# Cross attention on one core: the maximum shift on PE between the two halves of the weighted products

## The chip, the cores and the metric

The kernel runs on one core of a Trainium2 chip. The metric is the device time of one execution in microseconds. The kernel before takes 662.82 us (median of 3 runs, 662.68 to 664.25).

## The reference

One decoder layer on x of shape 4 x 512 x 128 in float32: a self attention with 16 heads of 64, a cross attention with 16 heads of 8 against 154 context tokens, and a gated block of experts, each behind a layer norm without scale and added to x. The change lies in the cross attention and in the layer norm that follows it:

```
x = x + cross(layernorm(x), ctx_1024, ctx_1024)
  energy = einsum('bhqd,bhkd->bhqk', Qh, Kh) * scale
  attn   = softmax(energy, axis=1)          # over the 16 HEADS, not over the keys
  out    = einsum('bhqk,bhkd->bhqd', attn, Vh)
  return out @ Wo.T + Wo_b
x = x + ffn(layernorm(x), ...)              # the expert scores need the layer norm of each batch
```

The softmax runs over heads: for each pair of query and key there are 16 numbers whose maximum is taken off, whose exponentials are summed, and which are divided by the sum.

## The kernel before

The cross attention is cut into 40 units of 64 queries. Units 0 to 7 hold the last 26 keys of all four batches, units 8 to 39 the first 128 keys of one batch after the other (8 units each). A unit's energies are a tile of 128 keys by 16 heads by 64 queries, two PSUM banks. Three such slots (banks 0 to 5) are used in turn (`slot_of`), bank 6 holds the weighted output, and bank 7 everything of the layer norm.

A unit w passes through these steps:

- PE, `energies(w)`, 16 matmuls (64 in the first eight units) into the slot. They wait until ACT's second exponential of unit w - 3, which had the slot before, is done.
- DVE, `max_heads(w)` (L883), the maximum over the heads, tile `xm`.
- PE, `shift_max(w)`, two matmuls of 512 columns with a negative identity that take the maximum off within PSUM. They wait for `x_max`.
- ACT, `exp_first(w)` (L623), tile `xe`. It waits for the shift.
- DVE, `sum_heads(w)` (L892), tile `xsum`.
- ACT, `log_sum(w)` (L631, L632), and POOL, the low part of the logarithm (L428).
- PE, `shift_log(w)`, four matmuls that take the logarithm off: two with its high part, two with its low part.
- ACT, `exp_second(w)` (L642): the weights of the softmax. POOL (L435) makes their low parts.
- PE, `weighted`, the products with the values. Two units make a tile of 128 queries. One call, `weighted(w, quarter)`, makes 4 heads of the tile, 16 matmuls. Iteration w calls it twice (quarter 0 and 1) for a tile whose units are 5 and 6 iterations older. There are weighted products from iteration 13 on.
- DVE, `out_tile` (L913), adds the two parts of a tile, in every other iteration.

Each engine works through its own list, in the order in which the code gives it. On PE iteration w is: energies of unit w, logarithm shift of unit w - 2, the two weighted calls, at most one product in bank 7, and the maximum shift of unit w. On ACT it is: a layer norm step if there is one, first exponential of w - 1, second exponential of w - 2, logarithms of w - 1. On DVE: `out_tile`, a layer norm step if there is one, maximum of w, sum of w - 1.

From iteration 21 on, each batch that is finished passes through the output projection, the addition to x, the layer norm and the expert scores. All of it uses bank 7, one step an iteration. With `since = w - 21`, the position in a group of eight is `since % 8`:

- 0: PE turns the four output tiles (`turn_tiles`, 4 transposes).
- 1: ACT copies them (L648), PE makes the output projection (`out_proj_3`).
- 2: DVE adds it to x (`resid_3`, L897), PE makes the centred x (`centre_3`).
- 3: ACT squares and copies it (`squares_3`, L447 and L448), PE makes the variance (`variance_3`).
- 4: ACT takes logarithm and exponential (L452, L456).
- 5: DVE scales (`norm_3`, L901), PE makes the scores (`expert_scores`, 16 columns a product).
- 6: DVE copies the scores (`keep_scores`, L905).

Groups begin at iterations 21, 29 and 37; the last energies are those of iteration 39. The products in bank 7 have float32 operands, those of the slots 16-bit ones. All matmuls are recorded under line 1064, a helper's; the tiles they write and read tell them apart: `ps<-r` with 96 rows are the energies, `xlog_hi` and `xlog_lo` the logarithm shift, `xv` and `xvl` the weighted products, `xm,minus_ident` the maximum shift, `xoT,xw`, `xT,cst`, `ln_sq,cst` and `proj_sb` the products of bank 7.

Of the kernel before, what the change touches and what calls it, by code (L numbers as in the profile page):

```python
# [53 lines left out]
def decoder(nc, x, ctx_main, ctx_left, wq, wk, wv, wo, bias_qkv, b_o, xwq, xwk, xwv, xwo, xbqk, xbo, xbv,  # L54
            proj, c12, win1, wout1, win2, wout2, bins, consts, out):
    with ExitStack() as stack:
# [212 lines left out]
        def slot_of(w):  # L269
            return ps[:, 2 * (w % 3):2 * (w % 3) + 2, :]  # L270
# [791 lines left out]
        def _(pe):  # L1062
            def mm(o, lhsT, rhs, start, stop):
                return pe.matmul(o, lhsT, rhs, start=start, stop=stop, skip_group_check=True)  # L1064
# [247 lines left out]
            def energies(w):  # L1312
                if w >= UNITS:
                    return
                if w >= 3:
                    pe.wait_ge(x_exp2, w - 2)
                slot = slot_of(w)
                for h in range(XH):
                    cols = slice(64 * (h % 8), 64 * (h % 8) + 64)
                    if w < UL:  # L1320
                        for b in range(B):
                            ks = slice(B * 128 + SLP * b, B * 128 + SLP * b + SLP)
                            last = mm(slot[SLP * b:SLP * b + SLP, h // 8, cols], keys[:, h, ks],
                                      queries[:, h // 4, b * T + 64 * w:b * T + 64 * w + 64], h % 8 == 0, False)
                    else:
                        b, q = divmod(w - UL, 8)
                        last = mm(slot[:, h // 8, cols], keys[:, h, b * 128:(b + 1) * 128],
                                  queries[:, h // 4, b * T + 64 * q:b * T + 64 * q + 64], h % 8 == 0, False)
                last.then_inc(e_done, 1)

            def shift_max(w):
                if w >= UNITS:
                    return
                pe.wait_ge(x_max, w + 1)
                for half in range(2):
                    last = mm(slot_of(w)[:, half, :].rearrange("p (h q) -> p h q", q=64), minus_ident[:, :],
                              xm[:, w % 2, :].unsqueeze(1).broadcast_to([128, 8, 64]), False, False)
                last.then_inc(x_shift, 1)

            def shift_log(w):  # L1340
                if not 0 <= w < UNITS:
                    return
                pe.wait_ge(x_exp, w + 1)
                for part, ready, count in ((xlog_hi, x_log, 2 * w + 1), (xlog_lo, x_lo, w + 1)):
                    pe.wait_ge(ready, count)
                    for half in range(2):
                        o = slot_of(w)[:, half, :].rearrange("p (h q) -> p h q", q=64)
                        last = mm(o, minus_ident16[:, :], part[:, w % 2, :].unsqueeze(1).broadcast_to([128, 8, 64]),
                                  False, part is xlog_lo)
                last.then_inc(x_shift2, 1)  # L1350

            def weighted(w, quarter):

                n, part = divmod(w - UL - 5, 2)
                if not 0 <= n < TILES:
                    return
                b, q = divmod(n, KT)
                if quarter == 0:
                    pe.wait_ge(x_low, 2 * (UL + 2 * n + 1) + part + 1)
                    if n:  # L1360
                        pe.wait_ge(x_out, n)
                s, cols = n % 3, slice(128 * q, 128 * q + 128)
                first = part * XH // 2 + quarter * XH // 4
                for h in range(first, first + XH // 4):
                    base = 256 * (n % 2) + 2 * XD * h
                    both, high = ps[:, 6, base:base + 2 * XD], ps[:, 6, base:base + XD]
                    mm(both, xa_hi[s][:, h, :], xv[:, b, h, :, :], h == 0, False)
                    mm(high, xa_lo[s][:, h, :], xv[:, b, h, 0, :], False, False)
                    mm(both, left_hi[:, h, cols], xvl[:, b, h, :, :], False, False)
                    last = mm(high, left_lo[:, h, cols], xvl[:, b, h, 0, :], False, True)  # L1370
                if part and quarter:
                    last.then_inc(x_pv, 1)

            def turn_tiles(b):
                pe.wait_ge(x_out, 4 * b + 4)
                if b:
                    pe.wait_ge(kept, b)
                for q in range(KT):
                    last = pe.transpose(ps[:, 7, 128 * q:128 * q + 128], xo[:, q, :], ident)
                last.then_inc(x_turned, 1)  # L1380

            def out_proj_3(b):
                pe.wait_ge(x_T, b + 1)
                mm(ps[:, 7, :], xw[:, 1, :], xoT[:, :], True, True).then_inc(x_proj, 1)

            def centre_3(b):
                pe.wait_ge(resid2, b + 1)
                mm(ps[:, 7, :], centre, xT[:, b * T:(b + 1) * T], True, True).then_inc(pe_ln3, 1)

            def variance_3(b):  # L1390
                pe.wait_ge(act_ln3, 4 * b + 2)
                mm(ps[:, 7, :], mean, ln_sq[:, :], True, True).then_inc(pe_ln3, 1)

            def expert_scores(b):
                pe.wait_ge(normed3, b + 1)
                for t in range(KT):
                    last = mm(ps[:, 7, t * E:(t + 1) * E], xn3[:, b, t * 128:(t + 1) * 128],
                              proj_sb[:, :], True, True)
                last.then_inc(scored, 1)

            for w in range(UNITS + 5):
                energies(w)
                shift_log(w - 2)
                weighted(w, 0)
                weighted(w, 1)
                since = w - 2 * UL - 5
                if since >= 0:
                    b = since // 8
                    if since % 8 == 0:
                        turn_tiles(b)  # L1410
                    if since % 8 == 1:
                        out_proj_3(b)
                    if since % 8 == 2:
                        centre_3(b)
                    if since % 8 == 3:
                        variance_3(b)
                    if since % 8 == 5:
                        expert_scores(b)
                shift_max(w)
            turn_tiles(B - 1)  # L1420
            out_proj_3(B - 1)
            centre_3(B - 1)
# [132 lines left out]
```

## Time and profile before

| | |
|---|---|
| median of 3 runs | 662.82 us (662.68 to 664.25) |
| profiled execution | 662.91 us |
| its span | 661.1 us |
| PE busy | 590.2 us (89%) |
| DVE busy | 447.5 us (68%) |
| ACT busy | 371.0 us (56%) |
| POOL busy | 369.2 us (56%) |
| units of the cross attention | about 440 to 564 us of the span |

The span runs from the first to the last instruction. Busy shares are averages over stages of different kinds. A PE row's duration is the time for which a matmul, or a row of merged ones, is in flight; matmuls overlap, so what PE needs for a piece of work is read from the start of one row to the start of the next.

### The profile page before, as it was taken

How to read it: one execution, taken by the hardware profiler on the slowest of the kernel's cores; microseconds unless marked ns; L12 is line 12 of the kernel's file. 1: busy time of each engine (PE TensorE's matmuls, PEld its weight loads, DVE VectorE, ACT ScalarE, POOL GpSimd, SP SyncE). 2: the span in 40 equal slices, each digit the busy share in tenths (PEclk: the TensorE clock that was granted, in tenths of full speed). 3: DMA queues.
4: the chain of work that ended last, by engine and by line, in shares of the span. 5: the costliest groups of instructions: out<-in, count | busy, mean ns of one | idle time of the engine just before them, and what ended most of it. 6: DMA issues, size and time to landing. Idle time of an engine off the chain costs nothing.

```text
span 661.1 us, 17240 instructions
## 1 busy us (share of the span) xinstructions
PE 590.2 (89%) x7236; PEld 330.9 (50%) x7236; DVE 447.5 (68%) x701; ACT 371.0 (56%) x570; POOL 369.2 (56%) x295
## 2 busy tenths in 40 slices
PE   4769999999999999999999999878899999736795
PEld 1235655656565666666666654323366667412231
DVE  2647767678787878778787715677888888572532
ACT  2636666566565655565655522347888887426440
POOL 1487787678767676666767770006887667500000
PEclk9979999999999999999999999988999999755588
DMA  8522242242423232332323200000000000000001
GB/s 258 134 57 50 52 96 49 53 94 49 98 57 90 66 82 66 81 83 64 82 65 90 58 2 0 0 2 3 2 2 3 2 2 4 1 0 0 1 22 41
DMA packets 33311, 32.43 MB, mean 49 GB/s; under 512 B 5361, under 2 KB 31186, under 8 KB 33234
## 3 DMA queue, kind: packets, MB, share of 16 engines
q1 hardware_dynamic: 33234, 31.33, 19.1%
q8 instruction: 57, 0.93, 0.6%
q14 instruction: 20, 0.16, 0.1%
HBM read 5.04 MB, written 1.05 MB: 9 GB/s over the span
## 4 chain that ended last, share of the span: by engine, by line
PE 66%; DVE 19%; ACT 6%; issue 5%; POOL 3%; DMA 1%; POOLq 0%; SPq 0%; DVEq 0%; ACTq 0%
PE ps L1064 63%; DVE m_q L812 6%; DVE xsum L892 4%; PE ps L1217 2%; DVE xe L767 2%; DVE parts L767 1%; POOL r L398 1%; POOL k_stack L365 1%; ACT r L642 1%; ACT xe L623 1%; DVE r L1022 1%; DMA biases<-in_bias_qkv 1%; DVE r L854 1%; ACT xlog L632 1%; ACT r L715 1%
## 5 line engine op out<-in xcount | busy, mean ns | idle before, releaser
L398 POOL TENSOR_TENSOR r<-r 128x1024 f16<-128x1024 f32 x128 | 239.7, 1895 | 91.9 <-ACT r L536 91.9
L812 DVE TENSOR_REDUCE m_q<-ps 128x2 f32<-128x1024 f32 x128 | 156.4, 1222 | 68.4 <-PE ps L1064 68.4
L1064 PE MATMUL ps<-r 96*128 96x64 f16 (+3 forms) x1536 | 157.1, 260 | 5.2 <-ACT r L642 2.1
L536 ACT ACTIVATE r<-ps 128x1024 f32<-128x1024 f32 x128 | 126.3, 1011 | 51.4 <-PE ps L1064 51.2
L1064 PE MATMUL ps<-v_hi,r 128*128 128x65 f16 x2048 | 105.0, 194 | 4.5 <-POOL r L398 4.5
L1064 PEld LDWEIGHTS ps<-r 96*128 96x128 f16 (+3 forms) x1536 | 70.4, 100 | 72.2 <-ACT r L642 9.3
L1064 PEld LDWEIGHTS ps<-v_hi,r 128*128 128x128 bf16 (+1 forms) x2048 | 99.0, 98 | 12.2 <-issue 6.8
L1064 PE MATMUL ps<-v_lo,r 128*128 128x64 f16 x1024 | 100.9, 193 | 0.0
L1064 PEld LDWEIGHTS ps<-v_lo,r 128*128 128x128 bf16 x1024 | 94.2, 99 | 0.2
L883 DVE TENSOR_REDUCE xm<-ps 128x64 bf16<-128x1024 f32 x40 | 49.0, 1225 | 21.0 <-PE ps L1064 20.1
L428 POOL TENSOR_TENSOR xlog_lo<-xlog,xlog_hi 128x64 f16<-128x64 f32 x40 | 12.3, 307 | 84.5 <-ACT xlog L632 84.5
L892 DVE TENSOR_REDUCE xsum<-xe 128x64 f32<-128x1024 f32 x40 | 48.5, 1211 | 3.0 <-ACT xe L623 2.9
L1064 PE MATMUL ps<-xn_hi,w_split 128*128 128x512 f16 x128 | 39.0, 387 | 6.4 <-DVE xn_lo L755 3.4
L623 ACT ACTIVATE xe<-ps 128x1024 f32<-128x1024 f32 x40 | 40.4, 1010 | 4.9 <-PE ps L1064 4.9
L435 POOL TENSOR_TENSOR r<-r 128x512 f16<-128x512 f32 x36 | 36.7, 1040 | 0.0
L552 ACT ACTIVATE r<-ps,biases 128x512 f16<-128x512 f32 x32 | 21.8, 682 | 18.6 <-PE ps L1217 18.6
L1064 PE MATMUL ps<-xm,minus_ident 128*128 128x512 bf16 x80 | 24.8, 392 | 5.5 <-DVE xm L883 5.5
L790 DVE RECIPROCAL rsum<-ps 128x4 f32<-128x4 f32 x64 | 11.4, 178 | 25.7 <-PE ps L1064 22.2
L518 ACT ACTIVATE parts<-ps,biases 128x512 f16<-128x512 f32 x16 | 11.0, 688 | 31.7 <-PE ps L1064 31.7
L1064 PE MATMUL ps<-xvl,r 128*128 128x16 f16 (+1 forms) x512 | 28.7, 168 | 0.0
L518 ACT ACTIVATE xe<-ps,biases 128x512 f16<-128x512 f32 x16 | 11.0, 688 | 31.5 <-PE ps L1064 31.5
L794 DVE TENSOR_TENSOR o_n<-ps,rsum 128x256 f32<-128x256 f32 x64 | 27.2, 424 | 2.2
(196 smaller groups left out, 1055.5 us busy)
## 6 DMA issues: line engine op xcount, KB each, us to landing
r<-parts SPq DMA_DIRECT2D x96, 128.0 KB, 2.5
r<-xe SPq DMA_DIRECT2D x96, 128.0 KB, 2.5
xT<-in_x SPq DMA_DIRECT2D x4, 256.0 KB, 5.8
r<-m_row SPq DMA_DIRECT2D x64, 1.0 KB
out_T<-xT SPq DMA_DIRECT2D x4, 256.0 KB
r<-in_wo SPq DMA_DIRECT2D x1, 512.0 KB, 7.7
r<-in_wq SPq DMA_DIRECT2D x1, 384.0 KB, 4.0
r<-in_wk SPq DMA_DIRECT2D x1, 384.0 KB, 4.4
```

What stands on the lines that cost most here:

```text
L398: pool.tensor_tensor(prob_lo[:, h, tiles, :], prob[:, h, tiles, :], prob_hi[:, h, tiles, :], ALU.subtract).then_inc(lo_pool, 1)
L435: pool.tensor_tensor(lo[:, heads, cols], a[:, heads, cols], hi[:, heads, cols], ALU.subtract).then_inc(x_low, 1)
L518: act.activation(parts[slot][:, 1, :], bank_p, ACT.Identity, bias=biases[:, 1, n % PAIRS:n % PAIRS + 1]).then_inc(k_hi, 1)
L536: act.activation(prob[:, h, 2 * half:2 * half + 2, :], st[half], ACT.Exp, scale=DH ** -0.5).then_inc(exp_done[half], 1)
L552: act.activation(oT_hi[:, n, :], bank_o, ACT.Identity, bias=biases[:, 2, n % PAIRS:n % PAIRS + 1]).then_inc(oT_hi_done, 1)
L623: act.activation(xe[:, w % 2, :, :], slot_of(w).rearrange("p a (h q) -> p q (a h)", q=64), ACT.Exp).then_inc(x_exp, 1)
L767: dve.scalar_tensor_tensor(parts[slot][:, 2, :], bank_p, biases[:, 0, n % PAIRS:n % PAIRS + 1], parts[slot][:, 0, :], ALU.add, ALU.subtrac ...
L794: dve.tensor_tensor(o_n[:, :, h, :], o_view[:, :, 0:DH], rsum[:, h, :].unsqueeze(2).broadcast_to([128, KT, DH]), ALU.mult).then_inc(o_done, 1)
L812: dve.tensor_reduce(m_q[:, slot, :, q], ps[:, 5:7, :], AX_X, ALU.max).then_inc(max_done, 1)
L883: dve.tensor_reduce(xm[:, w % 2, :], slot_of(w).rearrange("p a (h q) -> p q (a h)", q=64), AX_X, ALU.max).then_inc(x_max, 1)
L892: dve.tensor_reduce(xsum[:, w % 2, :], xe[:, w % 2, :, :], AX_X, ALU.add).then_inc(x_sum, 1)
L1064: return pe.matmul(o, lhsT, rhs, start=start, stop=stop, skip_group_check=True)
```

## The change

In the PE program the maximum shift of unit w is no longer the last call of iteration w but stands between the two weighted calls. What the shift computes and waits for is as it was, and so are all other calls and all other engines' programs.

```diff
                 energies(w)
                 shift_log(w - 2)
                 weighted(w, 0)
+                shift_max(w)
                 weighted(w, 1)
                 since = w - 2 * UL - 5
                 if since >= 0:
...
                     if since % 8 == 5:
                         expert_scores(b)
-                shift_max(w)
             turn_tiles(B - 1)
```

In iterations before 13 the weighted calls return at once and there is no product in bank 7.

## Rows read from the trace of the kernel before

**Rows 1.** Windows: us, busy PE, PEld, DVE, ACT, POOL (count), clock, DMA share, GB/s.

```profile
464.00:478.00 14.00, 11.44 (x110) 4.39 (x110) 11.67 (x11) 11.63 (x21) 11.47 (x16) 1.00 0.01 2
...
500.60:527.00 26.40, 25.71 (x453) 17.13 (x453) 22.03 (x25) 21.33 (x39) 18.56 (x25) 1.00 0.01 3
```

**Rows 2.** Timeline of iteration 18: start, us, engine, line, operation [idle before, releaser].

```profile
492.23 0.64 PE L1064 MATMUL ps<-r 96*128 96x64 f16 x16
...
492.87 0.59 PE L1064 MATMUL ps<-xlog_hi,minus_ident 128*128 128x512 f16 x2
...
492.91 1.23 DVE L883 TENSOR_REDUCE xm<-ps 128x64 bf16<-128x1024 f32 x1 [0.48 <-PE ps L1064]
...
493.75 0.17 PE L1064 MATMUL ps<-xv,w_split 128*128 128x16 f16 x1
...
493.95 1.02 ACT L642 ACTIVATE r<-ps 128x1024 f32<-128x1024 f32 x1 [0.17 <-PE ps L1064]
...
494.56 0.59 PE L1064 MATMUL ps<-xm,minus_ident 128*128 128x512 bf16 x2
...
495.03 0.64 PE L1064 MATMUL ps<-r 96*128 96x64 f16 x16
```

**Rows 3.** Timeline of iteration 23, the centre product's, with its neighbours.

```profile
506.07 1.10 PE L1064 MATMUL ps<-xoT,xw 128*128 128x512 f32 x2
...
507.21 0.75 DVE L897 SCALAR_TENSOR_TENSOR xT<-ps,xb_o,xT 128x512 f32<-128x512 f32 x1
...
507.44 0.63 PE L1064 MATMUL ps<-r 96*128 96x64 f16 x16
...
508.11 1.23 DVE L883 TENSOR_REDUCE xm<-ps 128x64 bf16<-128x1024 f32 x1
...
508.77 0.17 PE L1064 MATMUL ps<-xv,w_split 128*128 128x16 f16 x1
...
509.18 0.17 PE L1064 MATMUL ps<-xv,w_split 128*128 128x16 f16 x1
...
509.58 1.10 PE L1064 MATMUL ps<-xT,cst 128*128 128x512 f32 x2
...
510.52 0.59 PE L1064 MATMUL ps<-xm,minus_ident 128*128 128x512 bf16 x2
...
510.80 0.58 ACT L447 ACTIVATE ln_sq<-ps 128x512 f32<-128x512 f32 x1
...
510.96 0.43 PE L1064 MATMUL ps<-r 96*128 96x64 f16 x9
```

**Rows 4.** Waits from 478 to 563 us: total us, times, longest.

```profile
ACT xe L623 <- PE ps L1064: 1.4, 5, 0.4
```

**Rows 5.** Timeline of iteration 12: no weighted product between.

```profile
476.04 1.23 DVE L883 TENSOR_REDUCE xm<-ps 128x64 bf16<-128x1024 f32 x1 [0.48 <-PE ps L1064]
...
477.32 0.60 PE L1064 MATMUL ps<-xm,minus_ident 128*128 128x512 bf16 x2 [0.28 <-DVE xm L883]
```

**Rows 6.** Timeline of iterations 25 and 26.

```profile
514.38 0.67 ACT L452 ACTIVATE ln_lg<-ps,eps 128x512 f32<-128x512 f32 x1
...
514.47 0.63 PE L1064 MATMUL ps<-r 96*128 96x64 f16 x16
...
517.59 0.64 PE L1064 MATMUL ps<-r 96*128 96x64 f16 x16 [0.38 <-ACT r L642]
...
517.79 0.68 DVE L901 TENSOR_TENSOR w_split<-w_split,ln_rs 128x512 f32<-128x512 f32 x1
...
518.31 0.59 PE L1064 MATMUL ps<-xlog_hi,minus_ident 128*128 128x512 f16 x2
...
518.39 1.22 DVE L883 TENSOR_REDUCE xm<-ps 128x64 bf16<-128x1024 f32 x1
```

**Rows 7.** Timeline of iteration 28, the first logarithm product.

```profile
524.77 0.59 PE L1064 MATMUL ps<-xlog_hi,minus_ident 128*128 128x512 f16 x2 [0.20 <-ACT xlog L632]
```

**Rows 8.** Chain of waits after the last unit's exponential: start, us, what.

```profile
564.01 0.92 ACT xe L623
```

## The prediction

> **What bounds the kernel now.** I read the windows by stage first, then the timeline of single iterations, then the chain of waits and the table of waits. In the attention's third part, 500.60 to 527.00, the reader is to see that PE has a matmul in flight for 25.71 of 26.40 us, at granted clock 1.00, that is at 2.4 GHz [rows 1]; DVE, the next, has 22.03. Overlapping matmuls make that share look fuller than it is, so the starts have to be compared.
>
> The timeline of iteration 23 does that [rows 3]. Energies start at 507.44, the weighted products at 508.77 (the four logarithm products lie between), their second half at 509.18, the centre product at 509.58, the maximum shift at 510.52, the next energies at 510.96. No row has an idle note: energies and logarithms 1.33, halves 0.41 and 0.40, centre 0.94, shift 0.44, together 3.52 us, and that is the period. PE is full there. DVE's maximum runs from 508.11 to 509.34, and PE asks for it only at 510.52. So it is hidden with 1.2 us to spare, behind the second half and the centre product.
>
> A plain iteration (18) is near a tie of two limits [rows 2]. Its period is 495.03 - 492.23 = 2.80. ACT's second exponential ends at 493.95 + 1.02 = 494.97, and the next energies, which need its slot, start at 495.03, just when PE has finished the shift. Between the energies and the first logarithm product lie 0.64 here: that product waits for ACT's logarithm (rows 7 show such a wait by name).
>
> What waits for the shift is ACT's first exponential, and it hardly does: 1.4 us in 5 waits between 478 and 563 us [rows 4]. That is all that an earlier shift can give back directly.
>
> **The change.** No instruction is added or taken away. In each iteration from 13 on the two shift matmuls (0.44 us) move ahead of 16 matmuls of the second half (0.40) and ahead of the bank 7 product, if there is one. In iterations 0 to 12 nothing stands between, and in those from 40 on there is no shift. No DMA and no queue of SP or POOL is passed. What changes is the wait: PE now stops for the maximum earlier. Queued behind the stopped shift are the second half, the bank 7 product and the next energies; for the energies DVE's next maximum waits, and for the bank 7 product ACT's and DVE's layer norm work.
>
> When is the maximum ready? It starts 0.67 us after the energies (508.11 - 507.44) [rows 3]. Where nothing stood between, PE's shift started 1.28 us after the maximum (477.32 - 476.04) [rows 5]. So the shift can't start before t + 1.95, t being the start of the energies. PE would come to it at 1.33 + 0.41 = t + 1.74. PE stands for 0.21 us, where it was full before. The sum, by position in a group of eight iterations (21 is position 0):
>
> Iterations 13 to 20 (plain): energies to maximum 0.68, to shift 1.28, shift 0.44, half 0.40: 2.80, against 2.80 now. Nothing, within 0.03 each (0.2 in all). Iteration 21 has the same log wait and its transposes come on top in both orders: nothing.
>
> Position 1 (22, 30, 38): 0.21.
>
> Position 2 (23, 31, 39): here a second thing happens. DVE's residual addition needs the output projection, and DVE's maximum is queued behind it. The projection started at 506.07, the addition at 507.21, 1.14 later; with the shift moved, the projection is the last thing ahead of the energies, which start 0.94 after it. So the addition starts at t + 0.20 to 0.22 and the maximum some 0.67 later (the next DVE instruction starts 0.60 after one of 0.68 [rows 6], this one takes 0.75), at t + 0.89, not 0.67. The shift is at t + 2.17, and PE stands 2.17 - 1.74 = 0.43. With no overlap on DVE it would be 0.51.
>
> Position 3 (24, 32): 0.21. The squares on ACT, which started 0.16 before the energies (510.80 against 510.96), now wait for the centre product that runs directly ahead of these energies: it takes 1.10 and holds PE for 0.94, and a product's end is seen 0.04 later (506.07 + 1.10 to 507.21), so they start 0.16 + 0.04 = 0.20 after the energies, 0.36 later. ACT's second exponential had ended 0.8 us before its slot was wanted, so that is hidden here.
>
> Position 4 (25, 33): here ACT sets the period. The next energies at 517.59 wait 0.38 for the second exponential, which hangs on the layer norm's logarithm at 514.38, 0.09 before the energies at 514.47 [rows 6]. Now that logarithm waits for a variance product that ends 0.16 after the energies: it starts at t + 0.20. So 0.29 more; PE's own 0.21 lies inside.
>
> Position 5 (26, 34): the maximum starts at 518.39 (t + 0.80, behind DVE's normalisation) and the shift at t + 2.08. The first logarithm product already starts late, at 518.31 [rows 6], so PE would be there at 0.72 + 0.88 (the logarithm products, 492.87 to 493.75 [rows 2]) + 0.41 = 2.01: stall 0.07.
>
> Position 6 (27, 35): 0.21, of which 0.03 was idle before: 0.18. Position 7 (28, 36): the first logarithm product waited 0.20 for ACT [rows 7]; since the iteration ahead is 0.18 longer and this one's shift is ready at t + 1.95 when PE comes, that wait is now shared cover: -0.20. Position 0 again (29, 37) was full before: 0.22.
>
> First group (21 to 28): 0 + 0.21 + 0.43 + 0.21 + 0.29 + 0.07 + 0.18 - 0.20 = 1.19. Second (29 to 36), with 0.22 at its start: 1.41. Third: 0.22 + 0.21 up to the energies of 39. Behind these the end hangs on the first exponential of unit 39, from which the chain of waits runs through DVE and POOL to the end [rows 8]. That exponential is queued on ACT behind the squares of the last centre product. As in 23, the squares started 3.36 after the energies (510.80 - 507.44). Now the centre product starts at 2.17 + 0.44 + 0.40 = 3.01, ends at 4.11, and the squares start at 4.15: 0.79 later. Third group: 1.22. Sum: 1.19 + 1.41 + 1.22 = 3.82 us.
>
> The profiled execution took 662.91 us (span 661.1 and 1.8 around it), 0.09 above the median of 662.82. 662.91 + 3.82 = 666.73; I say 666.7.
>
> Bounds of the new wait: from below, it costs nothing and the 1.4 us [rows 4] and the 0.38 of positions 4, twice [rows 6], come back: -2.2. From above, all 27 iterations 13 to 39 pay 0.21, three pay 0.30 more, and positions 4 and the tail as above: 5.7 + 0.9 + 0.2 + 0.4, about 7. I take the sum, since it goes by rows at each position.
>
> Against the reading that PE is full stands the Trainium skill (Perfetto Trace Analysis, Identifying the Most-Contended Engine): matmul busy time is a poor measure of TensorE's headroom, the weight loads' busy share a better one. By it PE has 17.13 of 26.40 us here [rows 1], a third free, and 0.2 us a wait would vanish in it: 662.9. The starts in rows 3, which leave no gap, speak against it; it is the rival "same" below.
>
> **Rivals.** Only the stalls count: DVE's addition, ACT's squares and ACT's logarithm keep their cover, because the bank 7 products end no later relative to what needs them. Then 0.21 at positions 1, 2, 3, 4 (there at most as a shift of ACT's chain) with 5, 6, 7 and 0 as above, and no tail: (0.84 + 0.05) + (0.84 + 0.27) + (0.22 + 0.42) = 2.6, or 665.5. For it: these products are short. Against: rows 3 show the addition 1.14 after the projection's start, and the projection can't be earlier.
>
> Same: the wait falls into room that PE has in the starts though I see none, at most 0.1 an iteration: within 2 us, 662.9. For it the plain iterations, where the sum itself gives nothing.
>
> Faster, the other side: the early shift sets free ACT's first exponential in the five iterations in which it waited, and with it the second exponential at 25 and 33, for which PE stood idle. Price -1.4 - 0.76 = -2.2, 660.7. It decides if ACT, not PE, sets the period at positions 1 and 2. Against it: in those iterations PE has no idle time, so what ACT gains waits for PE.
>
> Much slower: all iterations pay, as in the upper bound, +7, 669.9. For it the tie in rows 2, where a few hundredths more per maximum would count in every plain iteration.
>
> The clock: 11.44 of 14.00 us busy kept 1.00 from 464 to 478 [rows 1], with more idle time than a stall of 0.43 in 3.95 makes, so I expect no fall. If it fell to 1.2 GHz, the 3.52 us of a full iteration would become 7.04, some 45 us over 13 of them, 708. The Trainium skill (TensorE: Matmul & The Clock Gate, HAM oscillation) warns that idle gaps between bursts of matmuls bring the lower clock back; by the row just named the trace speaks against that here.
>
> **Chances.** The sum 0.57, stalls only 0.18, same 0.10, faster 0.05, much slower 0.09, clock 0.01. Time 666.7. From 664.5 to 668.5 the range holds the first two cases, half of what lies between them and the third, and the unknown of 0.3 at each of three places (13 to 20, position 2, tail). 0.3% is 2.0 us and is about what can be told from no change: above 664.8 is slower. Faster 0.05; same 0.13 (the third case, and the low edge of the second); slower 0.82.
>
> **What would show it.** Right: PE waits for the maximum (DVE xm) between 478 and 563 us, where it never did, some 15 times and 3 to 4 us in total; iteration 22 lasts 3.73, 23 3.95, 24 3.73, 25 3.41; 13 to 20 keep 2.80 or 2.81; DVE's residual addition starts 0.2 after the energies; the squares of 23 start after the next energies; the first exponential no longer waits for PE. Wrong: side iterations of 3.52 again, or plain ones over 2.85, or squares that start before the energies.

## The result: 666.6 us, and where the 4 us went

The changed kernel takes 666.6 us (median of 5 runs, 665.75 to 667.55) against 662.82 us for the kernel before (5 runs, 662.34 to 664.25); the ratio is 1.0054, 95% interval 1.0040 to 1.0068. The forecast was 666.7 and slower. The profiled execution took 666.88 us, its span 665.1, 4.0 more than before.

Periods of the iterations, from the start of one unit's energies to the next in the timelines (us):

| iterations | before | after | forecast of the change | measured |
|---|---|---|---|---|
| 13 to 20, together | 22.51 | 22.50 | 0 | -0.01 |
| 21 | 3.26 | 3.28 | 0 | 0.02 |
| 22, 30 | 3.52 | 3.74 | 0.21 | 0.22 |
| 23, 31 | 3.52, 3.51 | 3.93 | 0.43 | 0.41, 0.42 |
| 24, 32 | 3.51, 3.52 | 3.74 | 0.21 | 0.23, 0.22 |
| 25, 33 | 3.12 | 3.43 | 0.29 | 0.31 |
| 26, 34 | 3.73 | 3.81 | 0.07 | 0.08 |
| 27, 35 | 2.61 | 2.80 | 0.18 | 0.19 |
| 28, 36 | 3.01 | 2.81 | -0.20 | -0.20 |
| 29, 37 | 3.05 | 3.28 | 0.22 | 0.23 |
| energies of 39 to its first exponential | 4.32 | 5.10 | 0.79 | 0.78 |

From the energies of iteration 13 to the last first exponential it is 85.75 us before (478.15 to 563.90) and 89.71 after (478.06 to 567.77): 3.96 us. I call this the stretch; it is what the experiments are compared by, in one profiled execution each. From there to the end both take the same, 97.2 and 97.3 us.

The timeline of iteration 23 of the changed kernel, with its neighbours (start, us, engine, line, operation, idle time before and what ended it); it answers to [rows 3]:

```profile
506.64 1.10 PE L1064 MATMUL ps<-xoT,xw 128*128 128x512 f32 x2
...
507.58 0.63 PE L1064 MATMUL ps<-r 96*128 96x64 f16 x16
...
507.78 0.75 DVE L897 SCALAR_TENSOR_TENSOR xT<-ps,xb_o,xT 128x512 f32<-128x512 f32 x1 [0.54 <-PE ps L1064]
...
508.45 1.22 DVE L883 TENSOR_REDUCE xm<-ps 128x64 bf16<-128x1024 f32 x1
...
508.91 0.17 PE L1064 MATMUL ps<-xv,w_split 128*128 128x16 f16 x1
...
509.72 0.60 PE L1064 MATMUL ps<-xm,minus_ident 128*128 128x512 bf16 x2 [0.26 <-DVE xm L883]
...
510.16 0.17 PE L1064 MATMUL ps<-xv,w_split 128*128 128x16 f16 x1
...
510.57 1.10 PE L1064 MATMUL ps<-xT,cst 128*128 128x512 f32 x2
...
511.51 0.63 PE L1064 MATMUL ps<-r 96*128 96x64 f16 x16
...
511.71 0.60 ACT L447 ACTIVATE ln_sq<-ps 128x512 f32<-128x512 f32 x1 [0.48 <-PE ps L1064]
```

The addition starts 0.20 after the energies and the maximum 0.87 after them. The first half of the weighted products would have been done at 508.91 + 0.41 = 509.32; the shift starts at 509.72, with DVE's maximum named as its releaser. The projection is now next to the energies, so DVE waits 0.54 for it, and the squares start at 511.71, after the next energies (511.51); before, they started ahead of them.

A plain iteration (18), which answers to [rows 2]:

```profile
492.12 0.63 PE L1064 MATMUL ps<-r 96*128 96x64 f16 x16
...
492.77 0.59 PE L1064 MATMUL ps<-xlog_hi,minus_ident 128*128 128x512 f16 x2
...
492.79 1.23 DVE L883 TENSOR_REDUCE xm<-ps 128x64 bf16<-128x1024 f32 x1 [0.45 <-PE ps L1064]
...
494.07 0.60 PE L1064 MATMUL ps<-xm,minus_ident 128*128 128x512 bf16 x2
...
494.94 0.64 PE L1064 MATMUL ps<-r 96*128 96x64 f16 x16
```

It takes 0.67 us to the maximum, 1.28 to the shift and 0.87 to the next energies, together 2.82. The first logarithm product still starts 0.65 after the energies, before 0.64, so PE comes to the shift (494.07) just as the maximum ends (492.79 + 1.23 = 494.02), and no wait is noted. The two chains, through the logarithm and through the maximum, tie here, and the earlier place costs nothing.

Position 4, which answers to [rows 6], and the last unit's exponential in the chain of waits, which answers to [rows 8]:

```profile
515.25 0.63 PE L1064 MATMUL ps<-r 96*128 96x64 f16 x16
515.45 0.69 ACT L452 ACTIVATE ln_lg<-ps,eps 128x512 f32<-128x512 f32 x1
...
518.68 0.64 PE L1064 MATMUL ps<-r 96*128 96x64 f16 x16 [0.49 <-ACT r L642]
```

```profile
567.77 1.04 ACT xe L623
```

The logarithm starts 0.20 behind the energies, before 0.09 ahead of them. The waits from 478 to 567 us (total us, times, longest):

```profile
PEld ps L1064 <- DVE xm L883: 2.5, 12, 0.3
...
DVE xsum L892 <- ACT xe L623: 1.9, 4, 0.6
DVE xT L897 <- PE ps L1064: 1.6, 3, 0.5
ACT ln_sq L447 <- PE ps L1064: 1.5, 3, 0.5
...
PE ps L1064 <- DVE xm L883: 0.8, 3, 0.3
```

PE's weight load for the shift (PEld) waits for the maximum in 12 iterations, where before it never did. The 3 waits at the product itself are not further ones: they lie in iterations 23, 31 and 39, which are among the 12. The wait of [rows 4] is gone: ACT's first exponential waits for no shift any more. It is now late behind the squares or the layer norm's logarithm instead, and DVE's sum waits 1.9 us for it.

**How much the agreement to 0.1 us is worth.** The windows from the last tile sum (`out_tile`) to the end, columns as in [rows 1], first the kernel before, then the first experiment below:

```profile
572.60:661.10 88.50, 56.62 (x122) 20.41 (x122) 39.13 (x158) 31.75 (x53) 0.19 (x1) 0.65 0.03 12
```

```profile
573.30:658.90 85.60, 52.70 (x122) 19.35 (x122) 39.14 (x158) 31.73 (x53) 0.21 (x1) 0.70 0.03 13
```

No edit touches this part; it took 88.5 us at a mean granted clock of 0.65 and 85.6 at 0.70. The part ahead of the stretch scatters too: in the nine kernels with a whole maximum, whose programs are the same up to there, iteration 13 starts between 474.79 us (experiment 8) and 480.20 (experiment 4). 29 runs of the kernel before, beside experiments 1 to 4, lie between 659.62 and 664.68 us. A single time therefore hardly tells a change of 1 us from none. In the stretch the clock is 1.00 in all profiles, and iterations 13 to 20 together take 22.50 or 22.51 us in all kernels with a whole maximum but that of experiment 3. So a verdict on small edits is read from the stretch, and the timed median and ratio are given beside it.

### The profile page after: what moved, and what is told of

The parts are those of the page before. It is cut to its first block, busy times and chain, and to the rows that moved or that the text cites. A ratio compares the mean times of both kernels' runs of the same rounds, so it can differ in the third digit from the quotient of the medians.

```text
span 665.1 us, 17240 instructions
## 1 busy us (share of the span) xinstructions
PE 590.9 (89%) x7236; PEld 333.1 (50%) x7236; DVE 448.0 (67%) x701; ACT 371.0 (56%) x570; POOL 368.8 (55%) x295
## 4 chain that ended last, share of the span: by engine, by line
PE 66%; DVE 19%; ACT 6%; issue 5%; POOL 3%; DMA 1%; POOLq 0%; SPq 0%; DVEq 0%; ACTq 0%
PE ps L1064 63%; DVE m_q L812 6%; DVE xsum L892 3%; DVE xm L883 2%; PE ps L1217 2%; DVE xe L767 2%; DVE parts L767 1%; POOL r L398 1%; POOL k_stack L365 1%; ACT r L642 1%; DVE r L1022 1%; DVE r L854 1%; DMA biases<-in_bias_qkv 1%; ACT r L715 1%; ACT xlog L632 1%
## 5 line engine op out<-in xcount | busy, mean ns | idle before, releaser
L1064 PE MATMUL ps<-xvl,r 128*128 128x16 f16 (+1 forms) x512 | 31.1, 168 | 0.0
```

## The experiments

The theory: the price is PE standing for DVE's maximum, plus the layer norm that is late on DVE and ACT because its products now run behind the shift. Rival A: breaking the weighted products in two costs, in itself. Rival B: only the lateness of the bank 7 products costs.

**1. Shift behind both halves, ahead of the bank 7 product.** Diff against the changed kernel:

```diff
                 weighted(w, 0)
-                shift_max(w)
                 weighted(w, 1)
+                shift_max(w)
```

> The shift stands behind both weighted halves but ahead of the bank 7 product. Theory (PE waits for DVE's maximum, and the layer norm is late behind the shift): PE comes to the shift at t + 2.14, after t + 1.95, so no stall (0.03 in iterations 23 and 31); left is what the later bank 7 product costs: 0.29 in iterations 25 and 33, 0.39 at the last exponential: about +1.0 us over before, 663.9. Rival A (splitting the weighted products in two is what costs): nothing is split, so 662.9. Rival B (only the late layer norm products cost, no stall): all of it stays, 666.6.

The stretch takes 85.96 us, 0.21 more than before, where I had about 1.0 more; the median is 662.44 us, ratio 1.0004 (0.9986 to 1.0022). Rival B falls: the lateness alone is not 4 us. The theory's two parts are seen: there is no stall (no wait of PE for the maximum is listed), and the layer norm is later (25 lasts 3.58, the last exponential starts 4.61 after the energies, 0.29 late). But iterations 22 to 24 last 3.43 or 3.44, not 3.52, and that I had not expected:

```profile
509.83 0.60 PE L1064 MATMUL ps<-xm,minus_ident 128*128 128x512 bf16 x2
510.27 1.02 PE L1064 MATMUL ps<-xT,cst 128*128 128x512 f32 x2
511.13 0.63 PE L1064 MATMUL ps<-r 96*128 96x64 f16 x16
...
511.33 0.60 ACT L447 ACTIVATE ln_sq<-ps 128x512 f32<-128x512 f32 x1
...
512.30 1.03 ACT L623 ACTIVATE xe<-ps 128x1024 f32<-128x1024 f32 x1
```

The centre product holds PE for 0.86 us here, 0.94 behind the small weighted products [rows 3]. What follows it isn't the reason: in the changed kernel the energies follow it too, and it holds PE for 0.94 (510.57 to 511.51). The squares come 0.20 after the energies and the first exponential, queued behind them on ACT, only 1.17 after. What PE saved, ACT's chain from the centre product to the next second exponential takes back at 25 (0.46 over before, where I had 0.29).

**2. First half, bank 7 product, shift, second half.** Against the changed kernel `shift_max(w)` and `weighted(w, 1)` both move behind the bank 7 product.

> First weighted half, bank 7 product, shift, second half. Theory: in the iterations with a long bank 7 product PE comes to the shift at t + 2.68, the maximum is hidden again, periods 3.52 as before, plain ones 2.80; the layer norm is no later than before. About +0.4 us from the group's iterations 27 to 29 (waits that change places), 663.2. That the shift is 0.4 us earlier than before gains nothing. Rival A (splitting costs): 666.6. Rival B (lateness of bank 7): 662.9.

The stretch takes 87.53 us, 1.78 more than before, where I had 0.4; the median is 663.04 us, ratio 1.0002 (0.9983 to 1.0020). The stall is gone as the theory says (22 to 24 last 3.51), but 25 lasts 3.62 in place of 3.12 and the end is 0.50 late, which I had not seen. The times don't show these 1.8 us: by the ratio this kernel is 0.1 us slower, and 1.3 at the upper end of the interval. What gave the rest back outside the stretch isn't shown. DVE's rows around iteration 23 (energies at 509.33):

```profile
509.50 0.42 DVE L913 TENSOR_REDUCE xo<-ps 128x128 f32<-128x256 f32 x1 [0.68 <-PE ps L1064]
509.85 0.74 DVE L897 SCALAR_TENSOR_TENSOR xT<-ps,xb_o,xT 128x512 f32<-128x512 f32 x1
510.50 1.21 DVE L883 TENSOR_REDUCE xm<-ps 128x64 bf16<-128x1024 f32 x1
```

With the second half last on PE, the tile sum (`out_tile`) waits for it, and the residual addition and the maximum are queued behind the tile sum on DVE: the maximum starts 1.17 after the energies, before 0.67. The shift doesn't wait for it, but DVE's sum stands behind it: that half a microsecond goes on through sum, logarithm and squares (3.86 after the energies of 23, before 3.36) to 25. So what moves behind in this order counts too, not only the shift.

**3. Shift ahead of both halves.** Against the changed kernel the call moves up one line.

> The shift stands ahead of both halves. Theory: the stall grows by the half (0.40) that no longer covers it, also in plain iterations: period 0.68 + 1.28 + 0.44 + 0.81 = 3.21 in 13 to 20 (2.80 before), 4.14 in 22 and 24, 4.36 in 23, 3.41 in 25, 4.22 in 26, 3.20 in 27; the last exponential 1.20 later: +14 us, 677. Rival A (splitting costs): nothing is split, 662.9. Rival B (only the late layer norm): 666.6, plain iterations unchanged at 2.80.

The stretch takes 99.59 us, 13.84 more than before; the median is 674.91 us, ratio 1.0173 (1.0144 to 1.0203), which is 11.5 us, some 2 less than the stretch shows; where these went isn't known. Iteration 22 lasts 4.14, 23 4.33, 24 4.15, 25 3.43, 26 4.22, 27 3.20, and 13 to 20 last 3.20 each (25.60 together); the last exponential starts 5.50 after the energies, 1.18 late. Two plain iterations on PE:

```profile
485.07 0.63 PE L1064 MATMUL ps<-r 96*128 96x64 f16 x16
...
487.02 0.61 PE L1064 MATMUL ps<-xm,minus_ident 128*128 128x512 bf16 x2 [0.46 <-DVE xm L883]
...
488.27 0.63 PE L1064 MATMUL ps<-r 96*128 96x64 f16 x16
...
490.21 0.61 PE L1064 MATMUL ps<-xm,minus_ident 128*128 128x512 bf16 x2 [0.46 <-DVE xm L883]
```

Nothing is split here, and it is the slowest, so splitting can't be the whole price; that it costs nothing in itself is seen in experiment 7, where the halves are split and 22 to 24 last as long as before. The price follows the length of the work that no longer covers the maximum.

**4. Between the halves only where there is no bank 7 product.** Diff against the changed kernel:

```diff
-                shift_max(w)
+                bank_7 = w >= 2 * UL + 5 and (w - 2 * UL - 5) % 8 in (0, 1, 2, 3, 5)
+                if not bank_7:
+                    shift_max(w)
                 weighted(w, 1)
...
+                if bank_7:
+                    shift_max(w)
```

> Shift between the halves only in iterations without a bank 7 product; in those with one it stands last, as before. Theory: plain iterations cost nothing (2.80 in 13 to 20; 27 to 29 together 0.2 more): about +0.4 us, 663.2, so nearly all of the price lies in the iterations with a bank 7 product. Rival A (splitting costs, about 0.14 in each of 27 iterations): 14 of 27 are split, +2.0, 664.9.

The stretch takes 86.05 us, 0.30 more than before; the median is 661.74 us, ratio 0.9986 (0.9964 to 1.0008). Iterations 13 to 20 take 22.51; 27 to 29 go from 2.61, 3.01, 3.05 to 2.80, 2.82, 3.23. So 3.66 of the 3.96 us lie in the iterations with a bank 7 product and in what hangs on them.

**5. The residual addition behind the maximum on DVE**, in the changed kernel.

```diff
-                    if since % 8 == 2:
-                        resid_3(since // 8)
...
                 max_heads(w)
+                if since >= 0 and since % 8 == 2:
+                    resid_3(since // 8)
```

> The changed kernel with DVE's residual addition behind the maximum of its iteration, not ahead of it. Theory: of the stall of 0.43 in iterations 23 and 31 the half that the addition makes goes, they last 3.73 (3.93 in the changed kernel), the others are unchanged; from the energies of 13 to the last first exponential 89.2 us (changed kernel 89.71, before 85.75). Rival (the addition is hidden, the whole stall is the maximum's): 3.93 and 89.7.

Iterations 23 and 31 last 3.74 us, the stretch 89.22; the one run took 664.65 us. The addition queued ahead of the maximum made half of the stall there, as forecast.

**6 and 7. Half a maximum**, in the order of before and in the changed one.

```diff
-                dve.tensor_reduce(xm[:, w % 2, :], slot_of(w).rearrange("p a (h q) -> p q (a h)", q=64),
+                dve.tensor_reduce(xm[:, w % 2, :], slot_of(w)[:, 0, :].rearrange("p (h q) -> p q h", q=64),
                                   AX_X, ALU.max).then_inc(x_max, 1)
```

> The kernel before with a maximum over the first 8 of the 16 heads only (left out: heads 8 to 15 in the maximum, not in the sum), so that DVE's maximum reads 512 elements and takes about 0.7 us. It is the partner of the next kernel: iterations 22 to 24 last 3.52 as before, since PE is full there; the plain ones get shorter.

> The changed kernel with the same maximum over 8 heads. Theory (what costs is PE standing for the maximum): the shift is ready at about t + 1.4, before PE comes to it at t + 1.74, so iterations 22 to 24 last 3.52 in place of 3.74, 3.93 and 3.74; left is the late layer norm on ACT (0.3 in 25 and 33, 0.4 at the end): from the energies of 13 to the last first exponential about 1.0 us more than the kernel with half a maximum in the old order. Rival (the new order itself costs, whatever the maximum's length): 4.0 us more, 22 to 24 at 3.74, 3.93, 3.74.

The stretch takes 83.07 us in the old order and 84.36 in the new: 1.29 more, not 3.96. The one run of each took 656.21 and 655.21 us; the parts outside the stretch, which scatter by more than this, turn the order round. The periods 22 to 24 are 3.51 or 3.52 in both, 13 to 20 take 20.98 in both, 27 to 30 are equal within 0.01. Left are 25 and 33 (3.06 to 3.49) and the end (4.26 to 4.69), 0.43 each. Iteration 23 in the new order:

```profile
502.37 0.63 PE L1064 MATMUL ps<-r 96*128 96x64 f16 x16
...
503.23 0.68 DVE L883 TENSOR_REDUCE xm<-ps 128x64 bf16<-128x512 f32 x1
...
504.11 0.59 PE L1064 MATMUL ps<-xm,minus_ident 128*128 128x512 bf16 x2
...
504.94 1.10 PE L1064 MATMUL ps<-xT,cst 128*128 128x512 f32 x2
...
505.88 0.63 PE L1064 MATMUL ps<-r 96*128 96x64 f16 x16
```

The maximum still starts 0.86 late behind the addition, but takes 0.68; the shift starts at 1.74, when the first half is done, with no idle note. The same order without the stall keeps only the layer norm's lateness, a little larger (0.43) than I gave it (0.3 and 0.4).

**8. The shift as in the first experiment, and ACT's first exponential ahead of the layer norm step.**

On PE against the kernel before, and on ACT:

```diff
                 weighted(w, 0)
                 weighted(w, 1)
+                shift_max(w)
...
-                shift_max(w)
```

```diff
+                exp_first(w - 1)
+                if since >= 0:
                     if since % 8 == 3:
                         squares_3(b)
                     if since % 8 == 4:
                         logs_3(b)
                         scale_3(b)
-                exp_first(w - 1)
                 exp_second(w - 2)
```

> The shift behind both halves and ahead of the bank 7 product, as in the first experiment, and on ACT the first exponential ahead of the layer norm step at positions 3 and 4. Theory: the early shift gives something only if ACT's first exponential isn't queued behind work that waits for the bank 7 product. Then 22 to 24 last about 3.43, 25 some 3.2 (3.58 in the first experiment), 26 some 3.45, the last first exponential starts 3.6 after the energies of 39 (4.61): from the energies of 13 to it about 83.4 us against 85.75 before, of which the end keeps some 0.2 of the last 0.7: about -1.8 us, 661.1. Rival (ACT's order is hidden anyway): as the first experiment, 86.0.

The stretch takes 83.54 us, 2.21 less than before; from the energies of 13 to the last tile sum it is 92.62 us against 94.43, 1.81 less. The median is 660.06 us, ratio 0.9961 (0.9943 to 0.9978): a small gain, but clear of 1, over the kernel before, and faster than the changed kernel. The centre product of 23, the energies of 24 and ACT's rows behind them (the helper's line is 1065 in this kernel):

```profile
506.40 1.02 PE L1065 MATMUL ps<-xT,cst 128*128 128x512 f32 x2
...
507.26 0.63 PE L1065 MATMUL ps<-r 96*128 96x64 f16 x16
...
507.37 1.00 ACT L623 ACTIVATE xe<-ps 128x1024 f32<-128x1024 f32 x1
...
508.27 0.59 ACT L447 ACTIVATE ln_sq<-ps 128x512 f32<-128x512 f32 x1
...
508.75 0.60 ACT L448 ACTIVATE w_split<-ps 128x512 f32<-128x512 f32 x1
...
509.22 1.03 ACT L642 ACTIVATE r<-ps 128x1024 f32<-128x1024 f32 x1
```

The first exponential starts 0.11 after the energies, in the first experiment 1.17. The centre product has ended by 507.42, so the squares follow the exponential without idle time; they come 1.01 after the energies, in the first experiment 0.20. Iterations 22 to 24 last 3.43 or 3.44, 25 lasts 3.15 and 26 3.39; the last exponential starts 3.59 after the energies.

**9. ACT's order alone**, with the shift last on PE as before (the ACT part of the last diff).

> The kernel before (shift last on PE) with ACT's first exponential ahead of the layer norm step at positions 3 and 4, that is the one edit of the last experiment without the earlier shift. Theory: the exponential now waits for a shift that ends 0.16 after the next energies, so 25 grows to about 3.4 (3.12 before), 26 shrinks to about 3.5 (3.73), 22 to 24 stay at 3.52; only the last exponential is earlier, 3.7 after the energies of 39 (4.32): from the energies of 13 to it 85.2 us (before 85.75, both edits together 83.54). Rival (ACT's order alone makes the gain): 83.5.

The stretch takes 85.51 us, 0.24 less than before (forecast 85.2); the median is 662.57 us, ratio 1.0009 (0.9990 to 1.0027). Iteration 25 lasts 3.43 and 26 lasts 3.48, and the last exponential starts 3.71 after the energies; 24 lasts 3.65, which I had at 3.52. Up to the last tile sum it is 95.10 us, 0.67 more than before. Counted to there, neither edit gains alone (the first experiment takes 94.64, 0.21 more), and both together gain 1.81. In the stretch they make +0.21, -0.24 and together -2.21.

## Why the prediction was right

**PE full at positions 1 to 3, and the wait.** Right: the iterations grew by 0.22, 0.41 and 0.23 for 0.21, 0.43 and 0.21. Experiment 3 shows that the stall grows when the cover shrinks, and 7 that it goes when the maximum is short. The waits are fewer than named: 12 with 2.5 us at PE's weight load, for some 15 with 3 to 4. From the starts it is 3.1 us: the shift comes 0.21 behind the end of the first half in nine iterations and 0.40 in three.

**The addition ahead of the maximum.** Right: experiment 5 takes 0.19 from 23 and 31 by that order alone.

**ACT's lateness at 25, 33 and the end.** Right in size in the changed kernel: 0.31 for 0.29, 0.78 for 0.79. In the pair with half a maximum, which has no stall, 0.43 of it remains at each place: that belongs to the product's place behind the shift.

**Plain iterations for nothing.** Right (22.50 against 22.51), though by a tie: with 0.40 less cover, in experiment 3, they last 3.20. The fall at position 7 came as forecast too: the first logarithm product of 28 starts 0.65 after the energies, before 0.84.

**The sum.** 3.82 forecast, 3.96 measured; the difference is 0.01 or 0.02 at most positions. That the time came out within 0.1 us also needs the last 88 us to take the same in both kernels; by the two windows above they might have differed by 3 us, and the starts of iteration 13 by 5, so that closeness is luck. The ratio alone gives 2.7 to 4.5 us.

**The rivals.** Stalls only (2.6) is too little: 25, 33 and the end show the lateness. Faster: the waits of [rows 4] did go, and gave nothing, since ACT then stood for PE elsewhere: the squares for the centre product (1.5 us), and the second exponential for the logarithm shift, as the prediction argued (7.1 us in 21 waits, before 4.3 in 21). Much slower falls with the plain iterations. Same: the prediction set the Trainium skill's advice on weight loads (Perfetto Trace Analysis, Identifying the Most-Contended Engine) against its own reading. The conclusion drawn from it, that a third of PE is free to take up a wait, fails here: weight loads filled 65% of the window in [rows 1], yet a wait of 0.21 us lengthened each full iteration by 0.22. The clock stayed at 1.00 (columns as in [rows 1]):

```profile
500.60:528.20 27.60, 26.47 (x458) 17.91 (x454) 21.92 (x24) 21.37 (x37) 18.46 (x25) 1.00 0.01 3
```

**Where my later forecasts failed.** Experiment 2: I forgot that the tile sum waits for the second half and stands ahead of the maximum on DVE. Experiment 1: I took a product's hold on PE (0.94) to be its own, and it depends on what runs ahead of it.

## What to carry to other kernels

Before an instruction that waits is moved up, look at what covers its wait now: here the maximum was ready 1.13 us before PE asked for it, and the work that moved behind the shift took 1.34 (0.40 and 0.94), so PE came 0.21 too early. Compare starts, not busy shares, to see whether the engine has room, and follow every instruction that is moved back, too, to what is queued behind its result on the other engines. An earlier release pays only if its consumer isn't queued behind something that the same move made later: up to the last tile sum the earlier shift and ACT's order together gained 1.8 us, and singly nothing.

## What the runs showed of the hardware that I had not expected

- A float32 product of 512 columns held PE for 0.94 us behind the small weighted products and 0.86 us behind the 512-column shift (experiments 1 and 8: 510.27 to 511.13). Behind the shift its first weight load starts 0.21 ahead of it (510.06), behind the weighted products 0.02 ahead (509.56 against 509.58). That this is the cause was not tried by itself.
- The last 88 us, at granted clocks between 0.50 and 1.00, took 85.6 to 88.6 us in kernels that are the same there, with mean granted clocks of 0.65 to 0.70 (the kernel before 88.5 us at 0.65, the changed one 88.6 at 0.67, experiment 8 87.1 at 0.66, experiment 1 85.6 at 0.70). In both windows shown above it was 0.50 from 580 to 610 us; from 630 to 655 it was 1.00 in experiment 1, and between 0.66 and 1.00 in the kernel before. What decides it stays open.
